# Transposing and copying ternary weights in attention's last turns, and making seven pairs of input rows there instead of six

**Profiler page.** One profiled execution on the slowest core, in us unless ns is written; L12 is line 12 of the kernel. 1 busy time (PEld: TensorE's weight loads), 2 busy tenths in 40 slices (PEclk: granted clock), 3 DMA queues, 4 the chain that ended last, 5 costly groups with the idle time before them and its releaser, 6 DMA issues.

```text
span 666.9 us, 10618 instructions
## 1 busy us (share of the span) xinstructions
PE 593.9 (89%) x3616; PEld 468.6 (70%) x3636; DVE 405.6 (61%) x790; ACT 293.7 (44%) x466; POOL 161.1 (24%) x242
## 2 busy tenths in 40 slices
PE   2879999865888757789999999999999999999995
PEld 1557777652455445568888888888888888888884
DVE  3646788767999934557756554555555554554553
ACT  3556656543998842534444332222322223333322
POOL 3617665647667736000000000000000000000000
PEclk9779999897999965989999999999999999999999
DMA  9500000002000013335555123122141112142111
GB/s 241 192 2 1 2 1 3 1 7 60 1 1 1 1 79 95 113 97 141 129 143 129 60 64 128 66 64 64 63 125 63 63 63 63 68 121 63 63 63 47
DMA packets 37416, 45.90 MB, mean 69 GB/s; under 512 B 10672, under 2 KB 24640, under 8 KB 37248
## 3 DMA queue, kind: packets, MB, share of 16 engines
q1 hardware_dynamic: 34288, 41.19, 20.6%
q0 software_dynamic: 1008, 3.67, 1.7%
q10 hardware_dynamic: 2080, 0.52, 0.4%
HBM read 41.04 MB, written 4.33 MB: 68 GB/s over the span
## 4 chain that ended last, share of the span: by engine, by line
PE 59%; ACT 1%; POOL 1%; DVE 1%; issue 1%; DVEq 0%; POOLq 0%
PE psY L1323 6%; PE psG L1310 6%; PE psY L1326 6%; PE psY L1325 6%; PE psG L1311 6%; PE psG L1312 6%; PE psU L1310 6%; PE psU L1312 6%; PE psU L1311 6%; PE psAux L1251 1%; PE psT L1251 1%; PE psY L1271 1%; PE psT L1336 1%; POOL r_rstd L1217 1%; ACT gw L1437 0%
## 5 line engine op out<-in xcount | busy, mean ns | idle before, releaser
L1409 ACT ACTIVATE act_hi<-x_tok 128x512 fp32r<-128x512 f32 x88 | 55.6, 632 | 161.9 <-DVE x_tok L1538 161.9
L1531 DVE TENSOR_TENSOR x_tok<-psU,x_tok 128x512 f32<-128x512 f32 x88 | 60.7, 691 | 103.3 <-PE psU L1312 100.8
L1542 DVE TENSOR_TENSOR act_lo<-x_tok,act_hi 128x512 fp32r<-128x512 f32 x88 | 60.9, 693 | 62.5 <-ACT act_hi L1409 62.4
L1403 ACT ACTIVATE x_tok<-psG 128x512 f32<-128x512 f32 x88 | 52.7, 600 | 58.3 <-PE psG L1312 58.2
L1323 PE MATMUL psY<-act_hi,wd_lo 128*128 128x512 f32 x176 | 71.1, 404 | 5.0 <-DVE act_lo L1542 5.0
L1228 POOL DMA_DIRECT2D out_dram<-x_tok x3 | 2.3, 775 | 300.9 <-DVE x_tok L1549 300.9
L1310 PE MATMUL psG<-h3T_hi,wg_lo 128*128 (+1 forms) x176 | 69.9, 397 | 0.3 <-DVE logit L1575 0.3
L1326 PE MATMUL psY<-act_hi,wd_hi 128*128 128x512 f32 x176 | 69.2, 393 | 0.0
L1311 PE MATMUL psG<-h3T_lo,wg_hi 128*128 (+1 forms) x176 | 69.1, 393 | 0.0
L1325 PE MATMUL psY<-act_lo,wd_hi 128*128 128x512 f32 x176 | 69.0, 392 | 0.0
L1312 PE MATMUL psG<-h3T_hi,wg_hi 128*128 (+1 forms) x176 | 69.0, 392 | 0.0
(11 more groups left out here) (224 smaller groups left out, 1157.5 us busy)
## 6 DMA issues: line engine op xcount, KB each, us to landing
cw_rows<-cw_spill SPq DMA_DIRECT2D x80, 128.0 KB, 2.9
cw_rows<-cw_spill SPq DMA_DIRECT2D x16, 224.0 KB, 2.9
cw_rows<-cw_spill SPq DMA_DIRECT2D x16, 192.0 KB, 2.6
w_stage<-in_L_ffn_w_gate_dram SPq DMA_DIRECT2D x11, 256.0 KB, 2.9
w_stage<-in_L_ffn_w_up_dram SPq DMA_DIRECT2D x11, 256.0 KB, 2.9
cw_rows<-cw_spill SPq DMA_DIRECT2D x16, 160.0 KB, 2.7
wg_nat<-in_L_attn_w_gate_dram SPq DMA_DIRECT2D x1, 2048.0 KB, 8.7
x_spill<-x_tok SPq DMA_DIRECT2D x1, 2048.0 KB, 7.3
```

Of the source, the lines that this page charges most:

```text
L1403: nc.scalar.activation(a[s % 2][:, :], psG[s % 2][:, :], ACT.Silu).then_inc(s_silu, 1)
L1409: nc.scalar.activation(a_hi[s % 2][:, :], a[s % 2][:, :], ACT.Copy).then_inc(s_ahi, 1)
L1531: nc.vector.tensor_tensor(a[s % 2][:, :], psU[s % 2][:, :], a[s % 2][:, :], ALU.mult).then_inc(s_t, 1)
L1542: nc.vector.tensor_tensor(a_lo[s % 2][:, :], a[s % 2][:, :], a_hi[s % 2][:, :].bitcast(F32), ALU.subtract).then_inc(s_alo, 1)
```

**Old kernel.**

- median of 3 runs: 669.58 us (667.63 to 670.13)
- the profiled execution: 668.8 us
- its span, first to last instruction: 666.9 us
- TensorE busy: 593.9 us (89%)
- VectorE busy: 405.6 us (61%)
- ScalarE busy: 293.7 us (44%)
- GpSimd busy: 161.1 us (24%)
- attention's last instruction ends: 147.88 us from the span's start
- the quantised layers run: from about 148.2 to 246.2 us

**Task.**

```python
x = x + cross_attention(layernorm(x), ctx)          # 16 heads, causal, 64 of the context's rows matter
x = x + attn(layernorm(x))                          # the quantised layers
x = x + experts(layernorm(x))                       # 16 experts, top 6

def activation_quant(x):
    s = 127.0 / clip(max(abs(x), axis=-1), 1e-05)
    return clip(round(x * s), -128.0, 127.0) / s
def weight_quant(w):
    s = 1.0 / clip(mean(abs(w)), 1e-05)
    return clip(round(w * s), -1.0, 1.0) / s        # -1, 0 or 1, times a scale
def bitlinear(x, w, g):
    return activation_quant(rmsnorm(x, g)) @ weight_quant(w).T
gate, v = split(bitlinear(x, w_gate, g_gate))       # 256 -> 2 x 1024
out = bitlinear(silu(gate) * v, w_down, g_down)     # 1024 -> 256
```

**Patch.** The 48 weight transposes and the six copies leave the quantised layers and go into attention's turns 9 and 10, into PSUM tiles that attention no longer needs there (R0, R1, the two `psS`, the two `psT`). `wgT` and `wdT` are therefore allocated before attention. Of the six copies VectorE now has two (it had four) and ScalarE four (it had two). The waits for them in the quantised layers go. `EARLY_PAIRS` becomes 7: the moments, rows and maxima of pair 6 go into attention too, and only pair 7 is left to the next block, its moments now at the very start of VectorE's order.

```diff
-EARLY_PAIRS = 6
+EARLY_PAIRS = 7
...
+        UP_WEIGHTS = {0: 1, 1: 2, 2: 3, 3: 4}
+        DOWN_WEIGHTS = {0: 5, 1: 6}
...
+                def up_weights_out(n):
+                    dve.wait_ge(s_wturn, UP_WEIGHTS[n])
+                    nc.vector.tensor_copy(*up_copy(n)).then_inc(s_wdve, 1)
...
+                    if i == NP + 1:
+                        up_weights_out(1)
...
+                    if i == NP + 1:
+                        up_weights_out(3)
...
-                    if 0 <= i - 3 < EARLY_PAIRS:
+                    if 0 <= i - 3 < EARLY_PAIRS - 1:
                         input_rows(nc, k, pool, i - 3)
...
+                input_rows(nc, k, pool, EARLY_PAIRS - 1)
...
+                def up_weights_out(n):
+                    act.wait_ge(s_wturn, UP_WEIGHTS[n])
+                    out, ps = up_copy(n)
+                    nc.scalar.activation(out, ps, ACT.Copy).then_inc(s_wact, 1)
...
+                    if i == NP + 1:
+                        up_weights_out(0)
...
+                up_weights_out(2)
+                down_weights_out(0)
+                down_weights_out(1)
...
+                def up_weights_turned(n):
+
+                    pe.wait_ge(s_tern, 6 * n + 3)
+                    pe.wait_ge(*((s_ksb, NP), (s_vbd, 2 * NP), (s_sub, 4 * NP - 1), (s_sub, 4 * NP))[n])
...
+                def down_weights_turned(n):
+
+                    pe.wait_ge(s_tern, 12 * n + 12)
+                    pe.wait_ge(s_pTsb, 4 * NP - 1 + n)
...
+                for n in range(2):
+                    down_weights_turned(n)
...
+                input_moments(nc, k, dve, NP - 1)
                 round_input(0)
                 round_input(1)
-                up_weights(1)
                 q_out(0)
-                up_weights(3)
                 round_input(2)
                 q_out(1)
-                for j in (6, 7):
-                    input_moments(nc, k, dve, j)
-                for n in range(2):
-                    down_weights(n)
...
-                        for j in (6, 7):
-                            input_tops(nc, k, dve, j)
+                        input_tops(nc, k, dve, NP - 1)
...
-                for j in (6, 7):
-                    input_rows(nc, k, pool, j)
+                input_rows(nc, k, pool, NP - 1)
...
-                pe.wait_ge(s_wTact, 2)
-                pe.wait_ge(s_wTsb, 2)
```

More of the change, by code:

```diff
@@ L332, in attention_stage, with up_copy, down_copy @@
         TERNARY_TURNS = (2, 5, 8, 9)
+        s_wturn, s_wact, s_wdve = (b.sem("a_" + n) for n in ("wturn", "wact", "wdve"))
+        psUpT = [R0[:, :, :].rearrange("p c t -> p (c t)").bitcast(BF16),
+                 R1[:, :, :].rearrange("p c t -> p (c t)").bitcast(BF16),
+                 psS[0][:, :].bitcast(BF16), psS[1][:, :].bitcast(BF16)]
+        psDownT = [psT[n][:, :, :].rearrange("p c t -> p (c t)").bitcast(BF16) for n in range(2)]
+        UP_WEIGHTS = {0: 1, 1: 2, 2: 3, 3: 4}
+        DOWN_WEIGHTS = {0: 5, 1: 6}
+        def up_copy(n):
+            return (k.wgT[:, :, n * 512:(n + 1) * 512], psUpT[n].rearrange("p (c o) -> p c o", c=DC))
+        def down_copy(n):
+            return (k.wdT[:, 4 * n:4 * n + 4, :], psDownT[n].rearrange("p (c d) -> p c d", c=4))
         with nc.Block() as block:
@@ L704, in project @@
                     last.then_inc(s_out, 1)
+                def up_weights_turned(n):
+                    pe.wait_ge(s_tern, 6 * n + 3)
+                    pe.wait_ge(*((s_ksb, NP), (s_vbd, 2 * NP), (s_sub, 4 * NP - 1), (s_sub, 4 * NP))[n])
+                    for c in range(4):
+                        for ic in range(DC):
+                            last = nc.tensor.transpose(psUpT[n][:, ic * 512 + c * P:ic * 512 + (c + 1) * P],
+                                                       k.wgq[:, 4 * n + c, ic * P:(ic + 1) * P], k.identb[:, :])
+                    last.then_inc(s_wturn, 1)
+                def down_weights_turned(n):
+                    pe.wait_ge(s_tern, 12 * n + 12)
+                    pe.wait_ge(s_pTsb, 4 * NP - 1 + n)
+                    for c in range(4):
+                        for dc in range(DC):
+                            at_col = (2 * c + dc) * P
+                            last = nc.tensor.transpose(psDownT[n][:, at_col:at_col + P],
+                                                       k.wdq[:, dc, (4 * n + c) * P:(4 * n + c + 1) * P],
+                                                       k.identb[:, :])
+                    last.then_inc(s_wturn, 1)
                 for i in range(NP + 3):
@@ L712, in _ @@
                         project(i - 3)
+                    if i == NP + 1:
+                        up_weights_turned(0)
                     if one:
@@ L733, in _ @@
                         out_transposed(i - 2)
+                    if i == NP + 1:
+                        up_weights_turned(2)
+                        up_weights_turned(3)
                     if two:
@@ L767, in bitlinear_stage @@
         psD = b.ps("psD", [P, D])
-        (s_round, s_wT, s_wTsb, s_wTact, s_xr, s_qT, s_qTsb, s_gate, s_v, s_silu, s_hid, s_ssq, s_hg) = (
-            b.sem("b_" + n) for n in ("round", "wT", "wTsb", "wTact", "xr", "qT", "qTsb", "gate", "v", "silu", "hid",
+        (s_round, s_xr, s_qT, s_qTsb, s_gate, s_v, s_silu, s_hid, s_ssq, s_hg) = (
+            b.sem("b_" + n) for n in ("round", "xr", "qT", "qTsb", "gate", "v", "silu", "hid",
                                       "ssq", "hg"))
@@ L951, in hq_out @@
                                          ).then_inc(s_hqTsb, 1)
[L953 to L959, removed]
                 silu(0)
@@ L1647, in build @@
             k.wmean = xb.sb("wmean", [P, 2])
+            k.wgT = xb.sb("wgT", [P, DC, 2 * INNER], BF16)
+            k.wdT = xb.sb("wdT", [P, IC, D], BF16)
             k.xg = xb.sb("xg_all", [P, NT, D])
@@ L1675, in build @@
                 attention_stage(nc, k)
[L1676 to L1680, removed]
+            bitlinear_stage(nc, k)
         k.out_v = out.rearrange("b s d -> (b s) d").rearrange("(n p) d -> p n d", p=P)
```

19 lines of the change are left out of this document (6 added, 13 removed).

**Effect.** Change in run time: -0.56%.

The changed kernel took 666.47 us (median of 20 runs, 660.82 to 667.66), the kernel before 669.83 (20 runs beside them, 662.62 to 672.01). The ratio is 0.9944 (95% interval 0.9923 to 0.9965): faster by 0.56%, about 3.7 us. The prediction was 665.7 in a range of 663.5 to 667.8, and faster. So by time the gain is shown once and not the second time, and the argument rests on the profiles: the stretch around the seam between the two blocks is 2.8 to 4.2 us shorter in each of the three profiles of the changed kernel than in each of the two of the kernel before.

The account below looks back on a forecast made before the run. TensorE's waits in the unchanged expert stage bound the kernel, so only time before that stage counts, with VectorE pacing the tiles. A +1.0, B −1.98, C −3.71, D +0.8 sum to −3.9: 669.58 to 665.7 us, range 663.5 to 667.8.

Parts of the forecast that it names:

- A: Tail of attention: added transposes, copies and a maximum start the next stage later, +1.0 us (0.8 to 1.3).
- B: Quantised stage's start to the first hid: without the weight transposes hid comes earlier, −1.98 us at full clock.
- C: First to second hid: GpSimd, with one pair left, no longer holds VectorE; 5.24 instead of 8.95 us, −3.71 us.
- D: TensorE's clock at the stage's start: falls after the longer rest and slows the first transposes and products, +0.8 us.
- the upper bound (2.0): Clock loss before the first hid if all four transposes and eight products run at low clock: 2.0 us.
- the half-weight given to the low stretch: First transpose to first hid: TensorE busy about half the time, so +0.8 taken from a 1.7 us full-clock loss.
- The price that the bound went by: Products before the first hid: eight taken as 3.26 us at granted clock 0.50 against 1.9, a 1.5 us loss.
- rival 1: Clock low for the whole first tile: D is 2.0, gain 2.7, time 666.9 us; chance 0.22.
- the second: Clock does not fall at the stage's start: gain 4.7, time 664.9 us; chance 0.20.
- the third: Clock stays low into the tiles, slower than before: 20 us of low tiles give 676.7 us; chance 0.05.
- the fourth: Second hid is not held by pair 7, so C is nothing: time 669.4 us; chance 0.05.

Follow-up runs that it names:

- a2: The changed kernel again, unchanged, for a second profile and time: median 665.48 us against 668.07 for the kernel before, ratio 0.999.
- e1: The kernel before with only seven pairs' rows in attention and pair 7's moments first; weights stay in the quantised layers: 665.75 us, ratio 0.9965.
- e2: The changed kernel with EARLY_PAIRS = 6 and pairs 6 and 7 handled as before, so only the weights move: 667.47 us, ratio 0.9972.
- e5: The changed kernel with unused identity transposes: 14 and 8 at the stage's start, 24 at the end of attention: 662.94 us, ratio 0.993.
- e6: e5 with 36 more unused transposes where TensorE waits between the first and second hid: 661.9 us, ratio 0.991.
- e3: The kernel before with only the moments of pairs 6 and 7 moved to the start of VectorE's order in the quantised layers: 666.07 us, ratio 0.9959.
- b2: The kernel before again, unchanged, for a second profile: first hid 7.38 us after the stage's start, stretch around the seam 93.99 us.

**Why the prediction was right, and where not.**

The direction and the size hold: −3.9 us forecast, −3.4 by the medians, −3.2 in the first pair of profiles (93.04 to 89.81). The second measurement by time (a2) shows no difference. Point by point:

- **A, +1.0:** +0.87, +1.32 and +0.91 in the three profiles of the changed kernel. ScalarE's copies and VectorE's maximum end the tail, 0.36 us ahead of the start, as worked out. Either is enough to lengthen it: last residual to start takes 2.42 us in e1, without the copies, and 2.66 in e2, without the maximum, where it was 1.83. The wait of scale steps for GpSimd came too, and makes the spread: in the first profile L277 took 0.50 us beside L250, 0.15 without; in a2, where GpSimd's rows came later beside VectorE's steps, L281 and L282 took 0.45 and 0.66, against 0.16 and 0.17.
- **B, −1.98 at full clock:** with the clock held, e5 and e6 give 4.37 us instead of 6.11, −1.74. The 0.2 missing lies in the products: they start 2.09 us after the start (2.15 forecast), and `hid` 2.28 later (2.0 forecast).
- **C, −3.71:** −3.70, in all three profiles of the changed kernel 5.24 to 5.25 us against 5.24 worked out; L277 ends with the gain product on GpSimd. That GpSimd's rows held the second `hid` is shown by e1 (5.25) and e2 (it stays at 8.1 without this part). e3 adds what the prediction did not see: GpSimd began late, and an earlier begin frees it with both pairs left.
- **D, +0.8:** mis-sized. The same start takes 6.27 us in the changed kernel and 4.37 with the clock held (e5, e6): 1.9 us, close to the upper bound (2.0), three times in three. The step that failed is the half-weight given to the low stretch: the rest of 2.7 to 3.1 us is followed by low clock for all of the first tile. The price that the bound went by was misread as well: the eight products of the earlier trace rows took 3.26 us at a mean clock of 0.58, since it rose among them; in e3 eight take 3.62 at 0.50. The Trainium skill (TensorE: Matmul & The Clock Gate, "What's actually happening") has the throttled clock as the default, which activity releases. Its rule, which I weighed as rival 1, gave the right D: the changed kernel's profiles agree with it (0.50 after the rest), and so do e5 and e6 (1.00, where transposes fill the rest). That the weight transposes kept the start fast, as the prediction went on from there, the runs don't bear out: b2, e1 and e3 have them there and fell to 0.50 all the same.

That the sum still came out is luck, owed to two things it did not contain. The tiles ran 0.56 us faster (67.02 to 66.46): in before the clock fell between the first and second `hid`, where TensorE had nothing to do, and the eight products behind the second `hid` took 3.26 us; in the changed kernel the wait is shorter and the clock is 1.00 there. All profiles divide by this: with a clock of 1.00 in the 4 us behind the second `hid` (seven profiles) it takes 66.39 to 66.47 us from there to the sixteenth, with 0.50 to 0.64 there (six) 67.02 to 68.21. The fillers of e6 against e5 try it apart: 66.44 and 68.21. A shorter wait alone does not hold the clock: e3 has 5.26 us between the two and 67.12 after. And the kernel before was itself slower at its start in its other profile than in the one shown, by 1.27 us (b2; 0.95 over the whole stretch). With D at 1.9 and B at −1.74 the forecast from the one profile would have been about −2.6.

The rivals: the first was right on the clock, and its total (−2.7, 666.9 us) is about as near to what was measured (−3.2 to −3.7, 666.47) as the forecast's −3.9; the second (no fall) did not occur in a profile of the changed kernel, and the third (low into the tiles) neither, though e5 shows a milder case of it, 1.75 us; the fourth is excluded by the 5.25 us.

**What to carry to other kernels.**

Before moving work out of a stage, look for what the stage's bottleneck waits for and whether its input is merely issued late: four small instructions moved up gave about seven tenths of what a rebuilt seam gave in the profile. Work that leaves an engine's gap is worth its length only if the clock in that gap stays; where TensorE's work thins out at a seam, price the products behind it at half clock from a row of the trace (one whose granted clock is 0.50 from end to end), and try filler transposes in every gap: e5 filled all but one and gained nothing in its profile. One profile of a kernel shows one state of the clock: take a second before using a stretch of it as the base of a sum.

**What the runs showed of the hardware that was not expected.**

- Filler transposes of the identity, 82 in all (24, 14, 8 and 36) and each about 0.06 us, brought the time from 665.48 to 661.9 us, 1.9 to 2.3 of it seen around the seam in the profiles; with 46 of them (e5) the clock fell one gap later.
- A rest of TensorE of 1.92 us at the seam was followed by full clock in one profile of before; in the next the clock fell to 0.50 (149 to 151), 1.5 us after the work had begun again. A rest of 1.93 to 1.98 us in attention was followed by 0.50 in nine profiles and by 1.00 in four. What decides between them was not settled.
- Small instructions of VectorE and GpSimd took longer here beside larger ones of the other engine. GpSimd's L237 took 0.33 us beside VectorE's rounding in the changed kernel and 0.19 before. VectorE's L277, 0.15 us by itself, took 1.49 to 1.50 us beside the gain product in every profile with one pair left there and 1.56 to 1.57 in before, b2 and e2; in e3, where it began later, it took 0.90. In all thirteen it ended within 0.03 us of the gain product's end.
